# Five early loads of a graph layer kernel are held back by a wait each

**Profile.** The page is one execution under the profiler, slowest core; times in us unless marked ns, Lnnn a source line. Parts: engine busy times, 40 slices in busy tenths (PEclk is TensorE's granted clock), DMA queues, the critical chain, the costliest instruction groups (busy, mean ns, idle before and its releaser), DMA issues.

```text
span 64.6 us, 989 instructions; the slowest of 8 cores (63.3 to 64.6 us)
## 1 busy us (share of the span) xinstructions
PE 57.3 (89%) x321; PEld 46.2 (71%) x321; DVE 43.2 (67%) x122; ACT 41.9 (65%) x106; POOL 3.5 (5%) x10
## 2 busy tenths in 40 slices
PE   5949579989999999999999999999999999999500
PEld 1303345845788888885588699999999999989400
DVE  0000846946999969605599999999885839837830
ACT  5300355555999655505799999999588954587640
POOL 1001211000000000070000000000000000000030
PEclk9999999999999999999999999999999999999999
DMA  0598999799999999999999999889810000000022
GB/s 0 143 312 158 306 344 293 211 280 299 348 380 361 339 303 306 276 262 340 391 346 298 326 288 271 254 273 221 207 54 0 0 0 0 0 0 0 0 81 81
DMA packets 6676, 13.49 MB, mean 209 GB/s; under 512 B 752, under 2 KB 2416, under 8 KB 6672
## 3 DMA queue, kind: packets, MB, share of 16 engines
q1 hardware_dynamic: 6624, 13.31, 67.9%
q0 software_dynamic: 48, 0.13, 0.6%
HBM read 13.18 MB, written 0.26 MB: 208 GB/s over the span
## 4 chain that ended last, share of the span: by engine, by line
PE 42%; DMA 38%; ACT 5%; DVE 5%; SPq 4%; issue 1%; ACTq 0%
DMA raw<-in_full 38%; PE ps_ax L435 20%; PE ps_half L435 14%; SPq L167 4%; DVE lo L313 2%; PE ps_z L474 2%; ACT hi L205 2%; PE ps_m L486 1%; ACT hi L203 1%; PE ps_z L495 1%; PE ps_z L464 1%; PE ps_z L466 1%; ACT y_out L231 1%; PE ps_z L465 1%; ACT std L225 1%
## 5 line engine op out<-in xcount | busy, mean ns | idle before, releaser
L205 ACT ACTIVATE hi<-raw 128x256 fp32r<-128x256 f32 (+1 forms) x43 | 20.9, 500 | 5.1 <-DMA raw<-in_full 4.4
L313 DVE TENSOR_TENSOR lo<-raw,hi 128x256 fp32r<-128x256 f32 (+1 forms) x43 | 22.6, 538 | 1.1
L435 PE MATMUL ps_ax<-hi 128*128 128x512 f32 (+1 forms) x62 | 19.5, 364 | 1.8 <-ACT hi L205 1.5
L203 ACT ACTIVATE hi<-raw 128x256 fp32r<-128x256 f32 x30 | 12.4, 414 | 9.9 <-DMA raw<-in_full 9.6
L435 PE MATMUL ps_ax<-hi,lo 128*128 128x512 f32 (+1 forms) x62 | 18.6, 349 | 0.0
L435 PE MATMUL ps_ax<-lo,hi 128*128 128x512 f32 (+1 forms) x62 | 18.5, 349 | 0.0
L308 DVE TENSOR_TENSOR lo<-raw,hi 128x256 fp32r<-128x256 f32 x31 | 13.0, 420 | 6.7 <-ACT hi L203 6.5
L435 PEld LDWEIGHTS ps_ax<-hi 128*128 128x128 f32 x62 | 11.2, 189 | 6.1 <-ACT hi L205 3.7
L435 PEld LDWEIGHTS ps_ax<-hi,lo 128*128 128x128 f32 x62 | 11.7, 189 | 1.6
L435 PEld LDWEIGHTS ps_ax<-lo,hi 128*128 128x128 f32 x62 | 11.7, 189 | 1.6
L435 PE MATMUL ps_half<-hi 128*128 128x256 f32 x24 | 6.9, 287 | 0.0
(11 more groups left out here) (60 smaller groups left out, 44.8 us busy)
## 6 DMA issues: line engine op xcount, KB each, us to landing
raw<-in_full SPq DMA_DIRECT2D x20, 384.0 KB, 11.3
raw<-in_first SPq DMA_DIRECT2D x12, 256.0 KB, 8.7
raw<-in_second SPq DMA_DIRECT2D x12, 128.0 KB, 3.6
par<-in_params SPq DMA_DIRECT2D x1, 580.0 KB, 12.3
out<-y_out POOLq DMA_DIRECT2D x1, 128.0 KB, 2.1
out<-y_out SPq DMA_DIRECT2D x1, 128.0 KB, 1.7
```

The source lines that it names most:

```text
L203: nc.scalar.activation(hi[:, s, X0:A0], raw[:, r, X0:A0], ACT.Copy).then_inc(x_hi_ready, 1)
L205: nc.scalar.activation(hi[:, s, cols], raw[:, r, cols], ACT.Copy).then_inc(hi_ready, 1)
L313: nc.vector.tensor_tensor(lo[:, s, cols], raw[:, r, cols], hi[:, s, cols].bitcast(F32), ALU.subtract).then_inc(lo_ready, 1)
L435: return nc.tensor.matmul(dst, x_part[:, s, x], adj_part[:, s, cols], start=start, stop=stop, skip_group_check=reopened)
```

**Starting point.**

| | before |
|---|---|
| time, median of 3 runs | 66.44 us (66.07 to 66.67) |
| profiled execution: time | 66.39 us |
| its span, slowest core (all cores) | 64.6 us (63.3 to 64.6) |
| TensorE busy | 57.3 us, 89% of the span |
| VectorE busy | 43.2 us, 67% |
| ScalarE busy | 41.9 us, 65% |
| SyncE's DMA queue | 13.31 MB, 67.9% of 16 engines' span |
| read from HBM | 13.18 MB |
| issue to landing of a full load, median | 11.3 us |

**Task.**

```python
def conv(x, a, eps, W, b):            # a: 4096 x 4096, x: 4096 x 128
    ax = a @ x
    h = ax + (1.0 + eps[0]) * ax
    for i in range(3):
        h = relu(h @ W[i].T + b[i])
    return h
merged = concatenate((conv(x, adj, eps1, W1, b1), conv(x2, adj, eps2, W2, b2)), axis=1)
return layernorm(x + merged @ Wm.T + bm)      # no scale, no shift
```

**Patch.** Before its DMA is started, each of loads 4 to 8 gets a wait: load i waits until the semaphore of load i - 4 has reached 16, that is, until all sixteen DMA engines have delivered their part of that load. Loads 0 to 3, load 9 and all after it have no new wait; as SyncE issues in order, they go out behind the held ones.

```diff
     RAW, SPLIT = 10, 20
     EPS = 1e-5
     WARM = 7
+    HELD = range(4, 9)
...
                 if RAW <= i < RAW + CT:

                     sp.wait_ge(x_own_taken, i - RAW + 1)
+                if i in HELD:
+
+                    sp.wait_ge(raw_landed[i - HELD.start], 16)
                 source = full[i] if i < FULL else first[i - FULL] if i < TILES else second[i - TILES]
                 sp.dma_start(raw[:, i % RAW, block_cols(i)], source).then_inc(raw_landed[i % RAW], 16)
```

**Outcome.** Slower: a run takes 1.9% more time than it did.

The change makes the kernel slower: ratio 1.019, 95% interval 1.013 to 1.026, so 66.42 x 1.019 = 67.7 us against 66.42 us.

What follows compares the result with a forecast made beforehand. Load landings were taken to bound the kernel up to tile 17, TensorE after. 66.44 us - 0.4 for earlier landings + 0.1 for later issue = 66.1 us, range 65.2 to 67.2 us.

Steps and rivals of the forecast that it cites:

- Up to tile 17 the landing of loads paces the kernel: Load landings set the pace up to tile 17, TensorE later; its matmuls on ps_ax waited 1.5 us in all.
- the change moves no bytes and adds no work: Whole kernel: bytes and work stay the same; the change only limits how far a fast DMA engine may run ahead.
- The held loads leave at least three more behind the slowest engine, so it should not run dry: During the held loads: the slowest engine keeps work queued; fast ones may pause and give up bandwidth to loads 1 to 6.
- the gain that was forecast: Early loads: loads 1 to 6 may land earlier, winning a quarter of TensorE's 1.5 us wait, 0.4 us.
- SyncE's later issues hardly shift, since they wait for lo_ready: From load 10 on, the order is as before and issue times hardly move, because lo_ready already holds them.
- The term of 0.1 us for later issue: Added to the forecast time for loads being issued later: 0.1 us.
- The strongest way to the other side: To 12 us: four loads too few, engines idle about 1 us, reaching load 17 whole: 67.3 us; any slower result, chance 0.24.

**Why the prediction was wrong.**

It said 66.1 us, 65.2 to 67.2 us. The kernel took 67.7 us (66.42 x 1.019), on the other side and outside the range.

**The main cause.** Four loads in flight are too few. With the change a held load leaves only when a load four places ahead has landed on all sixteen DMA engines, so the slowest engine gives the release; by then the engines that are ahead have most of the other three loads behind them. They run short of work before 14 us, in a part of the kernel that is bound by the loads, the cores fall behind by 0.9 us' worth of bytes, and load 16 lands 0.8 us later. How far back the waits reach decides it: loads 6 to 8 held for the load six ahead cost 0.1% (-0.4 to 0.6%), loads 4 to 8 for the load four ahead 1.9%, loads 3 to 8 for the load three ahead 3.6% (2.6 to 4.6%). One such wait is enough: with load 8 alone held for load 4, issued at 11.8 us instead of 5.3 us, the kernel took 2.0% longer (1.0 to 3.1%), and there the gap is plain: the first engines delivered load 7 at 12.1 us and load 8 only at 14.8 us, 2.6 us later, where 1.3 us lay between the two before. With load 8 released by the landing of load 3, 1.7 us sooner, the kernel took 0.3% longer (-0.1 to 0.7%); with load 9 held for load 4 in its place, 0.6% (0.2 to 1.0%). The DMA share from 12 to 14 us was 0.82 in the first and 0.97 in the other two. Late and crowded issue of the loads behind is not the cause: in the run with load 9 held, loads 10 to 14 left as late as with the change.

**What stays open in it.** Which of the five waits does it in the change itself is not isolated. There the gap is smaller and starts earlier: the first landings of loads 4 and 5 lie 1.8 us apart and those of loads 5 and 6 1.5 us (1.3 us each before), those of loads 7 and 8 hardly further than before (1.4 us), and the share is 0.94 from 8 to 12 us and 0.96 from 12 to 14 us. Load 8 left only 0.7 us later than in the run that cost 0.3%. Holding loads 4 and 5 alone cost nothing, and no run held loads 4 to 7 without load 8.

**"Up to tile 17 the landing of loads paces the kernel"** held. The delay of load 16 (28.8 to 29.6 us, mean of the cores) is found again in the mean span (64.0 to 64.8 us). It also held that the change moves no bytes and adds no work.

**"The held loads leave at least three more behind the slowest engine, so it should not run dry"** is the step that failed. It is true of the slowest engine and looks at the wrong one. Before, when load 4 had landed on all engines (11.5 us, mean of the cores), the mean engine had delivered load 5 (11.2 us) and the first one load 6 (also 11.2 us), with load 7 due from it at 12.6 us. If load 8 is only issued then, that engine has 1.1 us of work left, and a new load takes at least 2.8 us from issue to its first landing. Being ahead is not lasting either: the sixteen landings of a load lay 3.1 us apart at load 5 and 1.8 us at load 11, so the bytes that the engines ahead had moved early were used a few loads later. Limiting that brought the landings of loads 4 to 6 in 0.6 us sooner, the gain that was forecast, and load 12 1.3 us later. Holding only loads 4 and 5 did cost nothing: there the engines paused as well (share 0.95 from 8 to 12 us), but loads 6 to 9 followed within 2 us, the share was back at 1.00 from 12 us, and the landings had caught up by load 15.

**"SyncE's later issues hardly shift, since they wait for lo_ready"** failed as well. With the change that wait is no longer the last to end for loads 10 to 12. They went out at 7.1, 8.0 and 10.0 us before and at 11.8, 12.3 and 13.0 us after, since the queue issues in order and load 8 stands before them. The term of 0.1 us for later issue was to cover this.

**The strongest way to the other side** was that four loads in flight are too few, the engines idle for about 1 us in the early stretch and the loss reaches load 17 and the end whole: 67.3 us (66.44 + 1 is 67.4). Its mechanism was right and its time near, but that is in part luck, as the 1 us of idle time is not there. From 8 to 14 us the shares give 4 x (0.99 - 0.94) + 2 x (1.00 - 0.96) = about 0.3 us of it, against 0.4 and 0.6 us in the two other costly runs and at most 0.2 us in those that cost 0.6% or less. In bytes it is less still: by 14 us a core had moved 39 KB less than before, 0.1 us' worth, and the runs that cost 0.6% or less were 19 to 31 KB behind. The loss came after: 61 KB more from 14 to 16 us, and 210 KB from 16 to 22 us, when the engines were fully busy in both kernels but moved 306 GB/s a core instead of 341. Together that is 310 KB, 0.9 us at 341 GB/s. The three runs whose engines had run short the most showed this lower rate (281, 291 and 306 GB/s), three others showed 336 to 340; that with only the early holds lay between, at 324, and made up most of it by 28 us. Why the rate stays low is not settled: it might be the way in which the engines and cores then meet at the memory, but no run tested it, and none separates the gap from the low rate behind it.

**Why the profiled core lost 1.5 us and the mean only 0.8 us.** Late loads show at load 16, which stands behind the 580 KB of the parameters. By the timelines of the eight cores TensorE waited 1.0 us for it in the mean (0.6 to 1.5 us), and 0.3 us before. Its first product on half a tile started at 36.4 us in the mean, 0.6 us later than before, and at 37.0 us instead of 36.4 us on the slowest cores. The slowest core then waited another 0.58 us, up to 48.66 us, behind a late load of the second half, where the slowest core of before had no wait left; that makes 1.2 of the 1.5 us. These are single executions: in the other one behind the ratio, the slowest core's span was 65.5 us and not 66.1 us, at the same mean of 64.8 us.

By the Trainium skill, page "DMA: Bandwidth & Descriptors", section "Anatomy of one DMA — SWDGE (gpsimd) path", a DMA engine does not itself wait on semaphores: the issuing sequencer waits before dispatch, and the engines just consume their queues. This case's trace agrees in that all 7.5 us of the five new waits stand on SyncE's queue, and no load behind a held one passed it.

**What to carry to other kernels.**

A wait on "landed on all engines" is a wait for the slowest engine, while the queue must be deep enough for the fastest: count the distance from the fastest engine's position, and compare what is left to it with the time from issue to first landing. Where bandwidth sets the pace, earlier landings of the first loads are no gain if the total moved by the stage's last load falls; compare that landing, not the early ones. And a wait in an in-order issue queue holds everything behind it: here one wait on load 8 cost what all five did, and the same wait one landing sooner or one load later cost 0.6% or less.

**What the runs showed that was not expected.**

- DMA engines can be fully busy and yet 10 to 18% slower for some 6 us after they ran short of work: 306 GB/s a core with the change and 281 with load 8 alone held for load 4, against 341 before, at shares of 0.98 to 1.01.
- A short starvation can cost TensorE its clock, but need not. In the profiled execution of the kernel with load 8 alone held for load 4, core 6's TensorE did nothing from 30 to 31.9 us, waiting for a load, and from 32 us the granted clock was 0.50, the lower of the two levels (1.2 instead of 2.4 GHz), and came back between 34 and 36 us; the core's span was 67.2 us, where the other cores had 64.6 to 66.4. The length of the wait alone does not decide it: core 4 of the same execution waited longer, 2.16 us up to 32.19 us, and its clock stayed at 1.00. The waits of the changed kernel's profiled core (1.28 us at most) left its clock at 1.00 too. By the Trainium skill, page "TensorE: Matmul & The Clock Gate", section "HAM oscillation — how this bites in real kernels", a wait for DMA between matmuls can drop the clock so that the next ones start at half rate; the trace agrees for core 6 and shows no drop on core 4 (busy times by stretch of core 6; the last three columns are granted clock, DMA share and GB/s):

```profile
30.00:31.00 1.00, 0.01 (x1) 0.00 (x0) 0.00 (x0) 0.04 (x1) 0.95 (x1) 1.00 1.02 356
31.00:32.00 1.00, 0.05 (x1) 0.05 (x1) 0.49 (x2) 0.95 (x3) 0.30 (x1) 0.99 0.98 361
32.00:33.00 1.00, 1.00 (x3) 0.81 (x4) 1.00 (x3) 0.89 (x2) 0.00 (x0) 0.50 1.00 336
33.00:34.00 1.00, 1.00 (x4) 0.81 (x3) 0.95 (x2) 0.94 (x2) 0.00 (x0) 0.50 1.01 332
34.00:36.00 2.00, 2.00 (x8) 1.59 (x7) 1.72 (x3) 1.57 (x3) 0.00 (x0) 0.65 1.12 324
```

- The sixteen engines' landings of one 384 KB load lie 1.8 to 3.8 us apart (means of the cores, loads 5 to 19 before), more than the 1.0 to 1.6 us between the last landings of one load and the next (loads 5 to 15). The spread grows and shrinks with no wait that would set it: 3.1 us at load 5, 1.8 us at load 11, 3.8 us at load 17.
